# Householder steps of one network kernel: small operations placed on ScalarE and GpSimd, and the basis built step by step in place of the tree after them

### What does this kernel compute?

```python
deg = jnp.sum(A, axis=0) + jnp.sum(A, axis=1) - jnp.diagonal(A)
L = jnp.diag(deg) - A
L_norm = d_inv_sqrt[:, None] * L * d_inv_sqrt[None, :]
_, U = jnp.linalg.eigh(L_norm)
agg = jnp.einsum('mn,bnd->bmd', U.T, features)
h = jax.nn.relu(agg @ W1 + b1)
out = h @ W2 + b2
return jnp.einsum('nm,bmd->bnd', U, out)
```

### What does the change do?

The basis `qT` is no longer formed after the reduction. It starts as the identity, and each step multiplies v with it on TensorE, scales the product on ScalarE (`basis_change`) and subtracts it on GpSimd. The tree of block products in the bands stage, and its masks `pairs` on GpSimd, are gone. Of VectorE's small operations in a step, the unit column SE goes to ScalarE, and the old column ACM, the shift TT, the first entry vb0 and the masked factor FM (in two operations) go to GpSimd. ScalarE copies the first entry beside the squared norm (`s[:, 9:11]`), and PR reads it from there. Only TV, the product with tau, stands between the reciprocal and the dot product on VectorE. Semaphore declarations, most deleted lines of the bands stage and empty lines are left out here.

```diff
-LEVELS = 7
...
-        self.pairs = t.sb("block_pairs", [P, LEVELS, P])
-def reduction_stage(nc, c, lap, W):
+def reduction_stage(nc, c, lap, W, QT):
...
+        change = [t.sb(f"basis_change{n}", [P, P]) for n in range(2)]
-        SG, NR, SE, TT, TT2, PR, KD2, HH, N2, SUM, TV = (s[:, i:i + 1] for i in range(11))
-        columns = t.sb("reflector_columns", [P, 9])
-        ACM, FM, VTM, VS, VS2, TNEG, U, U2, SX = (columns[:, i:i + 1] for i in range(9))
+        SG, NR, TT, TT2, PR, KD2, HH, SUM, TV, N2, FIRST = (s[:, i:i + 1] for i in range(11))
+        columns = t.sb("reflector_columns", [P, 12])
+        SE, ACM, FIRST_MASKED, FM, VTM, VS, VS2, TNEG, U, U2, SX = (columns[:, i:i + 1] for i in range(11))
+        q_rows = t.psum("ps_basis_rows", [P, 512])
...
-            G.memset(W.pairs[:], 0.0).then_inc(pairs_ready, 1)
-            pool.wait_ge(pairs_ready, 1)
...
+            G.tensor_copy(QT[:].rearrange("p (r a) -> p r a", r=4),
+                          c["ident"][:].rearrange("p (a r) -> p r a", r=4)).then_inc(basis_ready, 1)
+            pool.wait_ge(set_up, 4)
+            for k in range(STEPS):
+                first = k + 1
+                vb0, mask2 = rows[k % 2][:, 0:1], below2[:, first:first + 1]
+                pool.wait_ge(updated, k + 1)
+                G.tensor_tensor(ACM, lap[:, first:first + 1], below[:, first:first + 1],
+                                ALU.mult).then_inc(old_column_ready, 1)
+                pool.wait_ge(norm_ready, k + 1)
+                pool.wait_ge(sign_ready, k + 1)
+                G.tensor_tensor(TT, SG, NR, ALU.mult).then_inc(shift_ready, 1)
+                pool.wait_ge(shift_ready, k + 1)
+                pool.wait_ge(rows_ready, k + 1)
+                G.tensor_tensor(vb0, vb0, TT, ALU.add).then_inc(first_entry_ready, 1)
+                pool.wait_ge(first_entry_ready, k + 1)
+                G.tensor_tensor(FIRST_MASKED, mask2, vb0, ALU.mult).then_inc(first_masked_ready, 1)
+                pool.wait_ge(first_masked_ready, k + 1)
+                pool.wait_ge(tau_ready, k + 1)
+                G.tensor_tensor(FM, FIRST_MASKED, W.taus[:, k:k + 1], ALU.mult).then_inc(factor_ready, 1)
+                pool.wait_ge(basis_ready, k + 1)
+                pool.wait_ge(basis_change_ready, k + 1)
+                G.tensor_tensor(QT[:], QT[:], change[k % 2][:], ALU.subtract).then_inc(basis_ready, 1)
         @block.tensor
         def _(pe):
@@ -308,6 +320,9 @@
                 MM(av_rows[:, 0:n], v.to_broadcast([P, P]), lap[:, first:], start=True, stop=True).then_inc(product_ready, 1)
                 MM(av, lap[:], v, start=True, stop=True).then_inc(column_product_ready, 1)
+                pe.wait_ge(basis_ready, k + 1)
+                MM(q_rows[:, 0:P], v.to_broadcast([P, P]), QT[:], start=True, stop=True).then_inc(basis_product_ready, 1)
                 A(SX, spread[:, k + 1:k + 2], ACT.Sign, bias=tiny[:, 0:1]).then_inc(column_signs_ready, 1)
+                act.wait_ge(column_signs_ready, k + 1)
+                A(SE, c["ident"][:, k + 1:k + 2], ACT.Copy, scale=SX).then_inc(unit_ready, 1)
                 act.wait_ge(spread_ready, k + 1)
                 A(NR, ps_x[:, 0:1], ACT.Sqrt).then_inc(norm_ready, 1)
                 A(SG, ps_x[:, 1:2], ACT.Sign, bias=tiny[:, 0:1]).then_inc(sign_ready, 1)
-                A(N2, ps_x[:, 0:1], ACT.Identity, bias=tiny[:, 1:2]).then_inc(norm2_ready, 1)
+                A(s[:, 9:11], ps_x[:, 0:2], ACT.Identity, bias=tiny[:, 1:2]).then_inc(norm2_ready, 1)
                 A(rows[k % 2][:, 0:n], ps_x[:, 1:1 + n], ACT.Copy).then_inc(rows_ready, 1)
                 act.wait_ge(tau_ready, k + 1)
@@ -331,6 +349,12 @@
                 A(VTM, below2[:, k + 1:k + 2], ACT.Copy, scale=VS2).then_inc(masked_ready, 1)
                 A(VS, VS2, ACT.Copy, scale=2.0).then_inc(scaled_ready, 1)
+                act.wait_ge(basis_product_ready, k + 1)
+                act.wait_ge(scaled_ready, k + 1)
+                if k > 1:
+                    act.wait_ge(basis_ready, k)
+                A(change[k % 2][:], q_rows[:, 0:P], ACT.Copy, scale=VS).then_inc(basis_change_ready, 1)
         @block.vector
         def _(dve):
             V = nc.vector
@@ -346,43 +370,35 @@
             dve.wait_ge(cleared, 2)
             V.tensor_tensor(spread[:, 1:2], lap[:, 0:1], below[:, 0:1], ALU.mult).then_inc(column_ready, 1)
+            dve.wait_ge(column_ready, 1)
+            V.tensor_copy(junk[:, 0:1], lap[:, 0:1]).then_inc(updated, 1)
             for k in range(STEPS):
                 first = k + 1
                 n = P - first
                 x = spread[:, first:first + 1]
                 v, tau2 = W.V[:, k:k + 1], W.taus[:, k:k + 1]
                 vb, rest = rows[k % 2], lap[:, first:]
-                vb0, mask, mask2 = vb[:, 0:1], below[:, first:first + 1], below2[:, first:first + 1]
-                dve.wait_ge(column_signs_ready, k + 1)
-                se = done(V.tensor_scalar(SE, c["ident"][:, first:first + 1], SX, None, ALU.mult))
-                own(se - 1)
-                acm = done(V.tensor_tensor(ACM, lap[:, first:first + 1], mask, ALU.mult))
-                own(se)
+                dve.wait_ge(unit_ready, k + 1)
                 dve.wait_ge(norm_ready, k + 1)
                 V.scalar_tensor_tensor(v, SE, NR, x, ALU.mult, ALU.add).then_inc(reflector_ready, 1)
                 dve.wait_ge(sign_ready, k + 1)
-                tt2 = done(V.tensor_scalar(TT2, SG, NR, 2.0, ALU.mult, ALU.mult))
-                tt = done(V.tensor_scalar(TT, SG, NR, None, ALU.mult))
+                done(V.tensor_scalar(TT2, SG, NR, 2.0, ALU.mult, ALU.mult))
                 dve.wait_ge(norm2_ready, k + 1)
-                both = done(V.scalar_tensor_tensor(SUM, NR, NR, N2, ALU.mult, ALU.add))
-                own(both)
-                dve.wait_ge(rows_ready, k + 1)
-                pr = done(V.scalar_tensor_tensor(PR, vb0, TT2, SUM, ALU.mult, ALU.add))
-                own(pr)
-                first_entry = done(V.tensor_tensor(vb0, vb0, TT, ALU.add))
+                own(done(V.scalar_tensor_tensor(SUM, NR, NR, N2, ALU.mult, ALU.add)))
+                own(done(V.scalar_tensor_tensor(PR, FIRST, TT2, SUM, ALU.mult, ALU.add)))
                 V.reciprocal(tau2, PR).then_inc(tau_ready, 1)
-                own(first_entry)
+                dve.wait_ge(first_entry_ready, k + 1)
                 dve.wait_ge(tau_ready, k + 1)
-                fm = done(V.tensor_scalar(FM, mask2, tau2, vb0, ALU.mult, ALU.mult))
-                tv = done(V.tensor_scalar(TV, vb0, tau2, None, ALU.mult))
+                done(V.tensor_scalar(TV, vb[:, 0:1], tau2, None, ALU.mult))
                 dve.wait_ge(product_ready, k + 1)
                 dot = done(V.tensor_tensor_reduce(out=junk[:, 0:n], in0=av_rows[:, 0:n], in1=vb[:, 0:n], scale=2.0,
                                                   scalar=0.0, op0=ALU.mult, op1=ALU.add, accum_out=KD2))
                 dve.wait_ge(column_product_ready, k + 1)
-                own(fm)
+                dve.wait_ge(old_column_ready, k + 1)
+                dve.wait_ge(factor_ready, k + 1)
                 tneg = done(V.scalar_tensor_tensor(TNEG, av, FM, ACM, ALU.mult, ALU.subtract))
                 own(dot)
                 hh = done(V.scalar_tensor_tensor(HH, KD2, TV, av_rows[:, 0:1], ALU.mult, ALU.subtract))
@@ -392,15 +408,14 @@
                     V.scalar_tensor_tensor(spread[:, first + 1:first + 2], VTM, HH, TNEG, ALU.mult,
                                            ALU.subtract).then_inc(column_ready, 1)
                 dve.wait_ge(half_ready, k + 1)
-                u = done(V.scalar_tensor_tensor(U, VS2, KD2, av, ALU.mult, ALU.subtract))
-                own(u)
+                own(done(V.scalar_tensor_tensor(U, VS2, KD2, av, ALU.mult, ALU.subtract)))
                 done(V.tensor_scalar(U2, U, tau2, 2.0, ALU.mult, ALU.mult))
                 dve.wait_ge(scaled_ready, k + 1)
                 own(done(V.scalar_tensor_tensor(rest, av_rows[:, 0:n], VS, rest, ALU.mult, ALU.subtract)))
-                done(V.scalar_tensor_tensor(rest, vb[:, 0:n], U2, rest, ALU.mult, ALU.subtract))
-def bands_stage(nc, c, lap, T, W):
+                V.scalar_tensor_tensor(rest, vb[:, 0:n], U2, rest, ALU.mult, ALU.subtract).then_inc(updated, 1)
...
-            pool.wait_ge(inner_copied, 1)
-            for level in range(LEVELS):
-                G.tensor_tensor(cross[:, level, :], S_all[:], W.pairs[:, level, :], ALU.mult).then_inc(cross_ready, 1)
...
             nc.tensor.matmul(pr[:, 0, :], c["ones"][:], work[:], start=True, stop=True)
             nc.tensor.matmul(pr[:, 1, :], c["ones"][:], work2[:], start=True, stop=True).then_inc(rows_ready, 1)
-            pe.wait_ge(diagonal_ready, 2)
-            pe.wait_ge(inner_copied, 2)
-            for level in range(LEVELS):
-                old, oldT = factor[level % 2], factorT[level % 2]
-                last = level == LEVELS - 1
-                pe.wait_ge(cross_ready, level + 1)
```

(69 more changed lines are left out.)

### Where does the old version spend its time?

How to read it: one execution, slowest core, us unless ns; L and a number is a source line. 1 busy time by engine, 2 the same in 40 slices (tenths; PEclk the granted TensorE clock), 3 DMA queues, 4 the chain that set the end, 5 groups by cost and what they waited for, 6 DMA issues and landing times. The chain is left out here.

```text
span 2272.5 us, 26917 instructions
## 1 busy us (share of the span) xinstructions
PE 1802.8 (79%) x7726; PEld 1234.4 (54%) x7726; DVE 1413.6 (62%) x6040; ACT 1228.7 (54%) x3035; POOL 276.1 (12%) x267
## 2 busy tenths in 40 slices
PE   3555555569889988998898853898886999999999
PEld 3444444445655646564656442555434667766776
DVE  7999999837777786778778776666564212211220
ACT  3444444447566655655575632877774444445442
POOL 1000000011221131022112111222100000000000
PEclk9999999979999999999999986999997999999999
DMA  3000000010000000000000000100032000000000
GB/s 154 1 1 1 1 1 1 1 42 1 1 0 1 1 0 1 1 1 0 1 1 1 1 0 13 50 26 32 37 108 59 19 10 19 19 10 19 19 19 19
DMA packets 14195, 39.37 MB, mean 17 GB/s; under 512 B 2784, under 2 KB 5216, under 8 KB 13664
## 3 DMA queue, kind: packets, MB, share of 16 engines
q1 hardware_dynamic: 14048, 37.65, 4.6%
HBM read 20.86 MB, written 16.78 MB: 17 GB/s over the span
## 5 line engine op out<-in xcount | busy, mean ns | idle before, releaser
L1345 ACT ACTIVATE layer_gates<-layer_bank,layer_gate_bias 128x256 f32<-128x256 f32 (+2 forms) x624 | 331.4, 559 | 130.6 <-PE layer_bank L1281 119.7
L1281 PE MATMUL layer_bank<-layer_state,layer_w_hh 128*128 128x256 f32 (+2 forms) x768 | 274.2, 438 | 0.0
L2027 PE MATMUL layer_bank<-layer_mixed,layer_w 128*128 128x512 f32 x512 | 223.5, 592 | 0.0
L1072 ACT ACTIVATE layer_normed<-network_x,layer_norm_shift,layer_norm_scale 128x128 f32<-128x128 f32 x400 | 165.6, 480 | 87.7 <-DVE layer_norm_shift L1064 87.7
L1279 PE MATMUL layer_bank<-layer_nodes_by_two,layer_w_ih 128*128 128x512 f32 x416 | 196.5, 607 | 11.0 <-DVE layer_nodes_by_two L1440 7.9
L303 PE MATMUL reduction_ps_x<-reduction_spread 128*128 128x128 f32 (+62 forms) x252 | 87.1, 443 | 135.9 <-DVE reduction_spread L392 132.0
L1281 PEld LDWEIGHTS layer_bank<-layer_state,layer_w_hh 128*128 128x128 f32 x768 | 146.2, 190 | 68.0 <-issue 32.0
L1058 POOL TENSOR_TENSOR layer_norm_scale<-layer_norm_variance,constant_neg_half 128x8 f32<-128x8 f32 x52 | 92.6, 1780 | 627.3 <-DVE layer_norm_variance L1053 627.3
L1279 PE MATMUL layer_bank<-layer_nodes_by_three,layer_w_ih 128*128 128x336 f32 x352 | 134.7, 482 | 33.0 <-DVE layer_nodes_by_three L1448 28.0
L2027 PEld LDWEIGHTS layer_bank<-layer_mixed,layer_w 128*128 128x128 f32 x512 | 95.5, 190 | 111.4 <-issue 111.4
L1279 PE MATMUL layer_bank<-layer_nodes_by_four,layer_w_ih 128*128 128x256 f32 x480 | 139.8, 385 | 18.0 <-DVE layer_nodes_by_four L1463 8.6
(11 more groups left out here) (386 smaller groups left out, 3779.3 us busy)
## 6 DMA issues: line engine op xcount, KB each, us to landing
x_kept<-network_x SPq DMA_DIRECT2D x16, 512.0 KB, 2.6
network_x<-x_kept SPq DMA_DIRECT2D x16, 512.0 KB, 3.6
result<-network_x SPq DMA_DIRECT2D x32, 256.0 KB, 2.0
layer_w_ih<-in_w_ihT SPq DMA_DIRECT2D x1, 1024.0 KB, 5.0
layer_w_hh<-in_w_hhT SPq DMA_DIRECT2D x1, 1024.0 KB, 7.0
layer_w<-in_l_w SPq DMA_DIRECT2D x1, 512.0 KB, 3.9
layer_w<-in_l_w SPq DMA_DIRECT2D x1, 256.0 KB, 3.9
layer_wg<-in_wg SPq DMA_DIRECT2D x2, 64.0 KB, 5.7
```

The lines of the kernel that those rows point to most:

```text
L1072: ins = self.nc.scalar.activation(out[:, b, :], x[:, b, :], ACT.Relu, bias=self.shift[s][:, b:b + 1], scale=self.scale[s][:, b:b + 1])
L1281: mm = MM(out, w_hh[:, p - 1, q * P:(q + 1) * P], state[s][:, 0:columns_of(p)], start=False, stop=True)
L1345: activated[s].done(A(gate[s][:, q, 0:n], tile(s, ("gate", *step, q))[:, 0:n], ACT.Tanh if q == 2 else ACT.Sigmoid, bias=bias[:, k:k + 1]) ...
L2027: mm = MM(to[:], w2[:, k, m * P:(m + 1) * P], T2[s][:, k, :, :], start=(k == 0), stop=(k == 1))
```

### How fast was the old version?

| what | before |
|---|---|
| median of 3 runs | 2271.55 us (2266.29 to 2273.2) |
| the profiled execution, its own time | 2274.19 us |
| span of the profiled execution | 2272.5 us |
| mean granted TensorE clock | 0.957 |
| busy PE / DVE / ACT / POOL | 79% / 62% / 54% / 12% |
| reduction stage, first to last instruction on the matrix | 16.8 to 441.9 us |
| bands stage, to its last instruction on ScalarE | 442.2 to 462.5 us |

### What happened to the run time?

Faster: a run takes 1.8% less time than it did.

| what | before | after |
|---|---|---|
| median | 2269.88 us (4 runs) | 2228.56 us (2227.5 to 2229.62, 4 runs) |
| ratio to before | 1 | 0.9818, 95% interval 0.9801 to 0.9836 |
| span of the profiled execution | 2272.5 us | 2227.6 us |
| mean granted TensorE clock | 0.957 | 0.962 |
| first transfer of the stage behind the bands stage is issued at | 464.05 us | 420.04 us |

The kernel is 41.3 us faster (37 to 45 by the interval). In the traces 44.0 of 44.9 us are won before the first layer begins (last row); the rest of the program is the same to 1 us. The granted clock was 1.00 (the 2.4 GHz level) in every 35 us stretch of the steps, before and after, so it plays no part.

A forecast was written before the change was run, and what follows sets the result against it. VectorE, almost without a gap, was taken to set the step by its operation count. 2271.5 - 48 (steps) - 10 (tree) gave about 2214 us, put carefully at 2217; range 2194 to 2248 us.

The forecast's parts named there:

- VectorE's count of operations: In the chain of 126 Householder steps: VectorE runs almost without a gap, so its operation count sets the 3.35 us step.
- three operations leave between reflector and column: On VectorE: second sign product, first entry and masked factor leave, 0.50 us a step, 0.40 after the tau wait.
- a wait on tau: Before the dot product: the one remaining product now waits for tau's reciprocal itself, costing about 0.10 us a step.
- GpSimd's five small operations: In each step: these operations sit beside the chain; the sum sets no separate cost for them.
- two operations leave between column and reflector: On VectorE: at most 0.05 to 0.10 us gained, as the square root is released only by TensorE's row.
- the basis work beside the chain: New product, copy and subtraction lie one step behind and should fit idle time; 0.05 us a step off for disturbance.
- the tree go for 9.8 us: End of the next stage: the tree of block products goes, saving 9.8 us, all on the path.
- net of 0.38 us a step: Over the 126 Householder steps: net saving of 0.38 us each, 48 us in all.
- the case for slower: Basis work and GpSimd's short operations in the chain add 0.65 a step against 0.45 saved: about 2287 us; slower 0.06.

### Why was the prediction right in direction and too large in size?

The main cause of the 41 us: VectorE has three operations fewer between the reflector and the next column. That way fell from 2.069 to 1.799 us in each of 125 steps (about 34 us), and with the small operations moved alone, the basis still built by the tree afterwards, the kernel was 32 us faster than before. The second cause is the tree itself: with only the basis moved into the steps the kernel was 11.6 us faster.

1. The prediction let VectorE's count of operations set the step. This was right between reflector and column, where the whole gain is. It does not hold between column and reflector: two operations left there and nothing was won.

2. It let three operations leave between reflector and column, worth 0.50 us, less 0.10 for a wait on tau: 0.40. This is the step that failed: it measured 0.27. Up to the dot product the gain is 0.37 in the mean, close to the forecast, but partly by luck. The three operations had held VectorE's queue for 0.11, 0.08 and 0.19 us (the second sign product, the first entry, the masked factor), 0.38 together and not 0.50; and the wait on tau cost nothing new, since the operation behind the reciprocal started 0.27 us after it both before and after. The loss comes behind the dot product. The prediction put GpSimd's five small operations beside the chain and nothing in the sum for waiting on them, but the last of them, the masked factor, is in the chain. The operation that reads it (the one that forms TNEG) followed the dot product by 0.146 us before; now it has to wait for operands of other engines and follows by 0.241. Until then these had been hidden behind VectorE's own queue. With GpSimd's factor computed early, from an older tau and without the first entry, the distance fell to 0.175, so GpSimd holds 0.066 of the 0.095 us; the rest coincides with the end of TensorE's column product, which was not tested by itself. With the factor back on VectorE the whole way was 1.875 us: moving this one operation, 0.19 us long in the queue, gave 0.076.

3. It let two operations leave between column and reflector, worth at most 0.05 to 0.10, as the square root limits that way. The reason was right, the number too high: 1.283 before, 1.285 after. What ended last was the square root, fed by TensorE's row. In the one step that the prediction read, the reflector started 0.20 us after the square root's end, which looked like room; in the mean it was 0.11 before the change already, and 0.11 after. Yet the move was not idle: with the unit column and the old column back on VectorE the way took 1.384 us and the kernel some 10 us more: there the reflector had to wait for VectorE's lengthened matrix update (point 4) and then for these two.

4. It put the basis work beside the chain and took off 0.05 for what it disturbs. It costs 0.006 us a step (3.084 with it, 3.078 without), and that in the last third of the steps, where the basis copy and the unit column on ScalarE hold up the square root a little. It does disturb: VectorE's second matrix update takes 0.42 us instead of 0.26 in a middle step while GpSimd subtracts. But it falls into 0.18 us in which VectorE would wait for the square root. In 111 of the 126 steps this update started under the subtraction, up to 0.18 us after its start, and ended 0.01 to 0.15 us after its end; the very last update, which started 0.08 us ahead of the subtraction, took 0.22 us and was not held. With only the basis moved, the update that reads PSUM and SBUF overlapped the same subtraction in all 126 steps and was nowhere more than 0.01 us longer than before. The Trainium skill bears on it: its page "SBUF — State Buffer", section "Who interferes with whom", says that a VectorE instruction with two inputs in SBUF contends with a GpSimd instruction that reads SBUF, through a shared port pair that is an exclusive lock, that the order of issue decides which of them blocks, and that a VectorE instruction with at most one SBUF input, outside the 2-port modes, does not contend. The traces agree with all three.

5. It let the tree go for 9.8 us. This was right in kind and 1.3 short: 11.1 by the traces. Besides the tree's tail behind VectorE's last operation (9.8), VectorE's work in that stage starts 1.32 us after the last update instead of 2.28, since GpSimd no longer prepares the tree's factors ahead of the mask that VectorE needs, and takes 0.3 less.

6. The sum was 48 + 10 = 58 us, softened to 54. Its net of 0.38 us a step lies within what its own terms allow (0.40, up to 0.10 more, 0.05 less), though it doesn't say how much it counts for the second one. The steps gave 33 and the stage 11, 44 by the traces and 41.3 by the timed runs. Of the case for slower, basis work and GpSimd's short operations in the chain, the basis work cost 0.006 us a step; GpSimd's factor did stand ahead of the scalars, with 0.066 us instead of the feared 0.65 for all of it.

### What carries over to other kernels?

When operations are taken off a saturated engine, look at each remaining one for the operands that others deliver: the gain ends where the last of them arrives. Here the reader of GpSimd's factor gave back 0.10 of 0.37 us. An operation moved away is worth its place in the queue only up to that point, so count it against the end of the transfer or product that its reader needs, not by its duration. And side work is placed by when it runs: one that locks out an instruction costs nothing where that instruction has slack behind it, so small operations taken away beside it can pay for it.

### What did the runs show of the hardware?

- GpSimd's operations on a 128x1 column took 0.19 us each (the old column up to 0.23), and four that depend on one another started 0.27 us apart. VectorE's operations of that size started 0.12 to 0.14 us apart when independent and 0.24 to 0.27 when each waited for the last one's result.
- The GpSimd subtraction of 128x128 took 0.45 to 0.46 us in all 126 steps, and VectorE's update stretched to its end even with few columns: 0.42 us with 3 columns (405.69 in the trace after, beside a subtraction from 405.64 to 406.09), where the last update of the stage, with 2 columns, took 0.22 beside its own subtraction: it had started at 408.56, ahead of the subtraction at 408.64.
- TensorE took one more 128-column product a step behind its two others, busy 26.5 instead of 17.9 us in stretches of 35, and the step stayed within 0.006 us of the one without it.
